# Second Hadamard transform as three elementwise levels and a 128x128 f32 product, last residual on ScalarE and GpSimd

**Trace summary.** One profiled execution on the slowest core, in us unless ns is written; L12 is line 12 of the kernel. 1 busy time (PEld: TensorE's weight loads), 2 busy tenths in 40 slices (PEclk: granted clock), 3 DMA queues, 4 the chain that ended last, 5 costly groups with the idle time before them and its releaser, 6 DMA issues. The chain is left out here.

```text
span 462.6 us, 7493 instructions
## 1 busy us (share of the span) xinstructions
PE 383.4 (83%) x2290; PEld 252.8 (55%) x2306; DVE 331.9 (72%) x865; ACT 258.3 (56%) x482; POOL 152.0 (33%) x161
## 2 busy tenths in 40 slices
PE   2578899999999999999997714778999999989795
PEld 1345455565554665555643302456777777768573
DVE  4374769877779787797877362568889898897742
ACT  1133676456775667756575222555675585755642
POOL 1221345334553335443341111133433333332310
PEclk9776999999999999999998566569999999999998
DMA  8930003000000000000000000000000000000001
GB/s 233 314 118 1 0 2 104 11 13 11 14 0 13 12 13 13 12 2 11 13 13 11 0 1 2 0 0 0 3 13 11 24 11 14 13 12 24 11 25 34
DMA packets 13642, 13.14 MB, mean 28 GB/s; under 512 B 2004, under 2 KB 12884, under 8 KB 13476
## 3 DMA queue, kind: packets, MB, share of 16 engines
q1 hardware_dynamic: 13604, 12.67, 9.1%
HBM read 10.57 MB, written 2.10 MB: 27 GB/s over the span
## 5 line engine op out<-in xcount | busy, mean ns | idle before, releaser
L884 POOL TENSOR_TENSOR c_h_lo<-c_hb,c_h_hi 128x512 fp32r<-128x512 f32 x32 | 40.8, 1274 | 72.0 <-ACT c_h_hi L927 66.7
L1022 PE MATMUL wide<-had,c_h_hi 128*128 128x512 f32 x128 | 54.0, 422 | 7.5 <-ACT c_q2T L938 7.5
L1022 PE MATMUL wide<-had,c_h_lo 128*128 128x512 f32 x128 | 51.2, 400 | 0.0
L1008 PE MATMUL wide<-c_q_T,w_tern_all 128*128 128x256 bf16 x256 | 38.3, 292 | 8.3 <-DVE c_hh L1120 6.9
L296 POOL TENSOR_TENSOR a_qk<-a_rot_c,a_rot_s 128x320 f32<-128x320 f32 x16 | 15.4, 962 | 72.6 <-DVE a_rot_s L677 72.6
L302 POOL TENSOR_TENSOR a_split_q<-a_qk,a_split_q 128x256 fp32r<-128x256 f32 x16 | 33.8, 2111 | 15.3 <-ACT a_split_k L394 15.3
L921 ACT ACTIVATE c_sl<-c_z 128x512 f32<-128x512 f32 x32 | 20.1, 628 | 29.4 <-DVE c_z L1111 29.3
L776 DVE TENSOR_TENSOR x_res<-x_res,bank 128x256 f32<-128x256 f32 x16 | 6.8, 422 | 40.9 <-PE bank L597 36.2
L1008 PEld LDWEIGHTS wide<-c_q_T,w_tern_all 128*128 128x128 bf16 x256 | 24.2, 103 | 20.7 <-DVE c_hh L1120 9.3
L586 PE MATMUL bank<-w_o,a_att 128*128 128x256 f32 x128 | 33.3, 405 | 1.9 <-issue 1.1
L563 PE MATMUL wide<-a_g_diag,a_row_sb 40*128 40x512 f32 x64 | 31.7, 615 | 2.6 <-DVE a_g_diag L696 2.6
(11 more groups left out here) (168 smaller groups left out, 1009.6 us busy)
## 6 DMA issues: line engine op xcount, KB each, us to landing
x_res<-in_x SPq DMA_DIRECT2D x4, 512.0 KB, 6.2
b_vT<-in_ctxT SPq DMA_DIRECT2D x16, 128.0 KB, 2.3
out<-c_yo SPq DMA_DIRECT2D x16, 128.0 KB, 1.7
w_raw_all<-in_wg SPq DMA_DIRECT2D x1, 1024.0 KB, 7.4
w_raw_all<-in_wu SPq DMA_DIRECT2D x1, 1024.0 KB, 9.8
w_raw_all<-in_wd SPq DMA_DIRECT2D x1, 1024.0 KB, 12.3
had_f<-in_h SPq DMA_DIRECT2D x1, 1024.0 KB, 4.9
w_o_raw<-in_Wo SPq DMA_DIRECT2D x4, 128.0 KB, 6.3
```

Source lines behind the costliest of these rows:

```text
L884: nc.gpsimd.tensor_tensor(h_lo[p][:, j::FQ, :], hb[j % 2][:, :].rearrange("c (m t) -> c m t", m=2), h_hi[p][:, j::FQ, :].bitcast(F32), ALU ...
L1008: mm = nc.tensor.matmul(dst[:, m * TOK:(m + 1) * TOK], w[:, k * FF + blk * P:k * FF + blk * P + P], q_T[p][:, k * TOK:(k + 1) * TOK], star ...
L1022: mm = nc.tensor.matmul(wide[:, 1 + i, m * 512:(m + 1) * 512], a[p][:, j + FQ * m, i * P:(i + 1) * P], had512[:, j, :], start=(j == 0 and ...
```

**Starting point.**

| what | value |
|---|---|
| time, median of 3 | 469.18 us (467.71 to 471.06) |
| span of the profiled execution | 462.6 us |
| TensorE busy | 383.4 us (83%) |
| VectorE busy | 331.9 us (72%) |
| ScalarE busy | 258.3 us (56%) |
| GpSimd busy | 152.0 us (33%) |
| feed-forward part | about 277 us to 462.6 us |

**Reference program.**

```python
x = x + attention(layernorm(x), Wq, Wk, Wv, Wo, head_scales)      # x is 16 x 128 x 256
x = x + wkv(time_decay, time_first, layernorm(x), ctx_2048)
x = x + ffn(layernorm(x), w_gate, w_up, w_down)

def act_quant(x):        # per token, 8 bits
    scale = 127.0 / clip(max(abs(x), axis=-1), EPS)
    return clip(round(x * scale), -128, 127) / scale
def h_bitlinear(x, w):   # fwht: normalized Walsh-Hadamard transform; weight_quant: ternary times one scale
    return einsum('bsh,oh->bso', act_quant(fwht(x)), weight_quant(w))
def ffn(h, w_gate, w_up, w_down):                                 # 256 -> 1024 -> 256
    return h_bitlinear(silu(h_bitlinear(h, w_gate)) * h_bitlinear(h, w_up), w_down)
```

**Modification.** The second Hadamard transform keeps its first level on VectorE, now written to `h1`. Two more levels become additions and subtractions of 128x512 on GpSimd (`h2`, `h3`; eight for each pair), and the remaining seven levels are one product of each 128x128 tile with a 128x128 f32 Hadamard matrix, 16 products of 128x128 by 128x128 for each pair, without high and low parts. The product with silu is written in place in PSUM (first half) and to `hs` (second half), so that the first level reads one operand from PSUM and one from SBUF; `up` alternates between two PSUM places. The residual is a scaled copy out of PSUM on ScalarE (`sd`) and an addition on GpSimd. The first half changes too: x is turned without normalisation, the mean is taken off after the first Hadamard (it falls in one column only), the deviation goes into the scales, and the quantised rows are turned in f32 without a bf16 copy. The pipeline has five stages (a to e), and the order of work within a round is new on every engine. In the attention part the 1 MB load of the 512-wide matrix and its copy on VectorE are gone.

```diff
-        had512 = sb("had512", [P, FQ, 512], F32R)
+        had128 = sb("had128", [P, P])
...
-                    if f is None and m is not None and b is not None:
-
-                        dve.wait_ge(s_ffc, 2 * 16)
-                        nc.vector.tensor_copy(had512[:, :, :].rearrange("p a b -> p (a b)"), had_f[:, :]).then_inc(s_cst, 1)
...
-                    nc.gpsimd.tensor_tensor(h_lo[p][:, j::FQ, :], hb[j % 2][:, :].rearrange("c (m t) -> c m t", m=2),
-                                            h_hi[p][:, j::FQ, :].bitcast(F32), ALU.subtract).then_inc(D["lo"], 1)
...
+                def level2(u, p, q, s):
+
+                    need(pool, D["bf"], 8 * u + 4 * (q + 1))
+                    need(pool, d_l3[s], 2 * u)
+                    nc.gpsimd.tensor_tensor(h2[:, q, s, :], h1[:, q, :], h1[:, q + 2, :],
+                                            ALU.subtract if s else ALU.add).then_inc(d_l2[q][s], 1)
+
+                def level3(u, p, s, o):
...
+                    nc.gpsimd.tensor_tensor(h3[p][:, s, o, :], h2[:, 0, s, :], h2[:, 1, s, :],
+                                            ALU.subtract if o else ALU.add).then_inc(d_l3[s], 1)
...
+                def residual(u, p, i):
+
+                    need(pool, d_sd[i], u + 1)
+                    need(pool, s_y[i], 16 * u)
+                    nc.gpsimd.tensor_tensor(yo[i][:, :], sd[i][:, :], x_res[:, 2 * u + i, :], ALU.add).then_inc(d_yo[i], 1)
...
+                def body(a, b, c, d, e):
+                    if a is not None:
+                        deviation(*a)
+                    if c is not None:
+                        level2(*c, 1, 0)
+                        level3(*c, 0, 0)
+                        level3(*c, 0, 1)
+                    if a is not None:
+                        diagonals(*a)
+                    if c is not None:
+                        level3(*c, 1, 0)
+                        level3(*c, 1, 1)
+                    if b is not None:
+                        level2(*b, 0, 0)
+                        level2(*b, 1, 1)
+                    if e is not None:
+                        residual(*e, 0)
+                    if b is not None:
+                        level2(*b, 0, 1)
+                    if e is not None:
+                        residual(*e, 1)
...
-                    nc.scalar.copy(h_hi[p][:, j::FQ, :], hb[j % 2][:, :].rearrange("c (m t) -> c m t", m=2)).then_inc(D["hi"], 1)
...
+                def scaled_down(u, p, i):
...
+                    nc.scalar.activation(sd[i][:, :], down[i], ACT.Identity, scale=os_[p][:, i:i + 1]).then_inc(d_sd[i], 1)
...
-                    for j in (2 * half, 2 * half + 1):
-                        for m in range(2):
-                            for part, a in enumerate((h_hi, h_lo)):
-                                mm = nc.tensor.matmul(wide[:, 1 + i, m * 512:(m + 1) * 512],
-                                                      a[p][:, j + FQ * m, i * P:(i + 1) * P], had512[:, j, :],
-                                                      start=(j == 0 and part == 0), stop=(j == FQ - 1 and part == 1))
...
+                def hadamard(u, p, i, s):
+
+                    need(pe, d_l3[s], 2 * (u + 1))
+                    need(pe, d_sd[i], u)
+                    for o in range(2):
                         for m in range(2):
+                            blk = 4 * m + 2 * s + o
+                            mm = nc.tensor.matmul(wide[:, 1 + i, blk * P:(blk + 1) * P],
+                                                  h3[p][:, s, o, m * TOK + i * P:m * TOK + (i + 1) * P], had128[:, :],
+                                                  start=True, stop=True)
+                    mm.then_inc(d_had[i], 1)
...
+                    nc.vector.tensor_tensor(here[:, 0:TOK], here[:, 0:TOK], sl[j % 2][:, 0:TOK], ALU.mult).then_inc(D["hp"], 1)
+                    nc.vector.tensor_tensor(hs[j % 2][:, :], here[:, TOK:2 * TOK], sl[j % 2][:, TOK:2 * TOK], ALU.mult).then_inc(D["hp"], 1)
+
+                def level1(u, p, j):
...
+                    nc.vector.tensor_tensor(h1[:, k, 0:TOK], here[:, 0:TOK], hs[j % 2][:, :], ALU.add).then_inc(D["bf"], 1)
+                    nc.vector.tensor_tensor(h1[:, k, TOK:2 * TOK], here[:, 0:TOK], hs[j % 2][:, :], ALU.subtract).then_inc(D["bf"], 1)
...
-                    nc.vector.scalar_tensor_tensor(out=yo[i][:, :], in0=down[i], scalar=os_[p][:, i:i + 1],
-                                                   in1=x_res[:, 2 * u + i, :], op0=ALU.mult, op1=ALU.add).then_inc(D["yo"], 1)
...
+                def body(a, b, c, d, e):
+                    if c is not None:
+                        level1(*c, 3)
+                    if b is not None:
+                        gated(*b, 0)
+                    if a is not None:
+                        moments(*a)
+                    if b is not None:
+                        gated(*b, 1)
+                    if a is not None:
+                        statistics(*a)
+                    if b is not None:
+                        hidden(*b, 0)
+                        hidden(*b, 1)
+                    if e is not None:
+                        largest(*e, 0)
+                        largest_clip(*e, 0)
+                    if b is not None:
+                        gated(*b, 2)
+                    if e is not None:
+                        inverse2(*e, 0)
+                        steps2(*e, 0)
+                    if b is not None:
+                        level1(*b, 0)
+                        level1(*b, 1)
+                    if a is not None:
+                        centre(*a)
+                        extent(*a)
+                        extent_clip(*a)
+                        inverse(*a)
+                        steps(*a)
+                    if b is not None:
+                        gated(*b, 3)
+                    if e is not None:
+                        largest(*e, 1)
+                        out_scale(*e, 0)
+                        largest_clip(*e, 1)
+                        inverse2(*e, 1)
+                        steps2(*e, 1)
+                    if b is not None:
+                        hidden(*b, 2)
+                    if a is not None:
+                        factor(*a)
+                    if b is not None:
+                        level1(*b, 2)
+                        hidden(*b, 3)
+                    if e is not None:
+                        out_scale(*e, 1)
+                pipeline(dve, NP, 5, NP, body)
...
-        "h512": (h512 / 32.0).astype(np.float32),
+        "h128": (had[:P, :P] / 32.0).astype(np.float32),
```

More of the change, by code:

```diff
@@ L265, in _ @@
                 sp.dma_start(had256[:, :, :], t["h256"].rearrange("(k p) n -> p k n", p=P)).then_inc(s_ffc, 16)
[L266 to L270, removed]
+                sp.dma_start(had128[:, :], t["h128"]).then_inc(s_ffc, 16)
+                for u in range(2, NB):
+                    load(u, u % 2)
             def diagonal(p):
@@ L817, in decoder_layer @@
         TOK = 2 * P
+        STEPS = (0, 2, 1, 3)
         with ExitStack() as ph:
@@ L869, in _ @@
             def _(sp):
-                with sp.Fori(0, NP) as u:
+                for u in range(NP):
                     for i in range(2):
-                        sp.wait_ge(D["yo"], 2 * u + i + 1)
+                        sp.wait_ge(d_yo[i], u + 1)
                         sp.dma_start(out[2 * u + i, :, :], yo[i][:, :]).then_inc(s_y[i], 16)
@@ L917, in _, with rows_of_x, quantised @@
                 act.wait_ge(s_rnd, 1)
+                def rows_of_x(u, p):
+                    need(act, D["t"], u + 1)
+                    need(act, D["hx"], u - 1)
+                    nc.scalar.copy(x3T[p][:, :], turn[:, :]).then_inc(D["x3T"], 1)
+                def quantised(u, p, i):
+                    need(act, D["qs"], u + 1)
+                    need(act, D["tq"], u - 1)
+                    nc.scalar.activation(qm[p][:, i * C:(i + 1) * C], hx[:, i * C:(i + 1) * C], ACT.Identity,
+                                         scale=qs[p][:, i:i + 1], bias=round_c[:, :]).then_inc(D["qm"], 1)
@@ L918, in silu, with turned, scale_rows @@
+                def turned(u, p):
+                    need(act, D["tq"], u + 1)
+                    need(act, D["u"], 4 * (u - 1))
+                    nc.scalar.activation(q_T[p][:, :], turn[:, :], ACT.Identity, bias=round_n[:, :]).then_inc(D["qT"], 1)
+                def scale_rows(u, p):
+                    need(act, D["ts"], u + 1)
+                    need(act, D["z"], 4 * (u - 1))
+                    nc.scalar.copy(s_row[p][:, :], turn_s).then_inc(D["srow"], 1)
                 def silu(u, p, j):
@@ L997, in _, with turn_x @@
+                pipeline(act, NP, 5, NP, body)
             @block.tensor
             def _(pe):
-                def gate_up(u, p, j):
+                pe.wait_ge(s_ffc, 2 * 16)
+                def turn_x(u, p):
+                    need(pe, D["srow"], u)
+                    for k in range(KC):
+                        for i in range(2):
```

(38 more changed lines are left out.)

468 lines of the change are left out of this document (184 added, 284 removed).

**Forecast.** TensorE was taken to set the feed-forward pace, VectorE close behind. Full rounds save 6.5 us, start 4, attention part 1 to 2, drain costs 5: about 7 us, so 469.2 becomes 462 us, range 448 to 474.

**Outcome.** New time over old: 0.952, so faster.

The kernel after takes 446.23 us (median of 4 runs, 444.27 to 449.39) beside 470.12 us (467.71 to 472.23) for the kernel before on the same chip: a ratio of 0.952, with a 95% interval of 0.946 to 0.958. The profiled execution has a span of 444.4 us.

What follows compares the result with a forecast made beforehand.

Steps and rivals of the forecast that it cites:

- TensorE sets the pace, and loses 8 us for 2 to 3.5 us: Feed-forward pair: TensorE limits the old kernel; 32 products, about 8 us, give way to 16 f32 products of 2 to 3.5 us.
- VectorE's own work is about 15.5 us: Feed-forward pair: VectorE keeps nearly all its work, losing the residual (about 0.5 us twice) and small operations, leaving about 15.5 us.
- 2 to 3 us for GpSimd's interference and gaps: Feed-forward round: allowance for small VectorE operations beside busy GpSimd and for gaps, giving a pace of 17.5 to 18.5 us.
- The strongest way to the other side: Nearly every small VectorE operation waits out a 1.27 us GpSimd addition: pace 20 us and more, 476 us; slower by over 1%: 0.22.
- Six full rounds: Feed-forward part: six rounds at the new pace of about 18 us save about 6.5 us.
- The start is shorter by some 4 us: Start of the feed-forward part: some 4 us saved, as the turn of x no longer waits for the normalisation.
- The fifth stage lengthens the drain by 5 us: End of the feed-forward pipeline: the added fifth stage costs some 5 us in the drain.
- 1 to 2 us from the load and copy that went away in the attention part: End of the attention part: dropping the large matrix's load and copy gives back 1 to 2 us.

**Why the prediction was wrong.**

It forecast 462 us, 448 to 474 us, and a faster kernel; measured were 446 us. The direction was right and the gain was three times as large as forecast. All of it is in the feed-forward part, which took 22.0 us less (185.3 to 163.3 us), where the terms of the forecast for that part come to 5.5 us: 6.5 us from the full rounds and 4 us from the start, less 5 us for the drain.

The main cause of the measured gain has two parts. In the full rounds (19.09 to 15.92 us for a pair), TensorE's Hadamard products went from 7.5 to 3.6 us, and VectorE, which now sets the round, has only 13.9 us of work of its own and 1.7 us of waits. With the new products made twice, so that TensorE has its old load, the round went back to 19.47 us and the whole kernel to 0.999 of the time before. In the rounds that fill the pipeline (51.85 to 38.81 us for the first three), x is turned before its deviation is known. The old kernel with this alone, its normalisation left out, took 45.6 us for these rounds.

The step that failed most is the start, put at 4 us, where the first three rounds gave 13.0 us; then the fifth stage, put at a loss of 5 us, which lost 0.2 us; then the full rounds, put at 6.5 us, where three of them gave 9.15 us, as VectorE's own work was put 1.6 us too high. These three misses are 9.0, 4.8 and 2.65 us, which is the 16.5 us between 5.5 and 22.0. Term by term:

- **"TensorE sets the pace, and loses 8 us for 2 to 3.5 us" of each pair: right in kind, slightly off in size.** The new products took 3.6 us and TensorE's busy time fell from 17.8 to 14.8 us, where 13 to 14 us were forecast. That this relief is needed was shown by making the new products twice: the full round went back to 19.47 us and the whole kernel to 0.999 of the time before (0.988 to 1.010). That it isn't enough was shown too: the old kernel with the same relief alone (half of its Hadamard products left out) went only from 19.09 to 18.00 us a round. Its chain of waits is a loop through VectorE, ScalarE, GpSimd and TensorE, in which no single engine is full.
- **"VectorE's own work is about 15.5 us": too much by 1.6 us. This is the largest part of what put the pace at 18 us in place of 15.9.** The trace after has 15.6 us of VectorE busy time, of which 1.7 us is waiting for GpSimd, so 13.9 us of its own. The old busy time had the same two things in it, work and waits, and they were not taken apart before the sum: in an old round one addition took 1.45 us beside 0.42 us for its like, and the factor of 128x2, which met another GpSimd operation, 0.68 us beside 0.22 us when it waits for nothing, about 1.5 us together. Moreover, the 17.46 us that the forecast read for VectorE belong to a stretch of 20.00 us; a round of 19.09 us had 16.56 us. Less the waits and 0.95 us for the residual that is 14.1 us, close to the 13.9 us measured.
- **"2 to 3 us for GpSimd's interference and gaps": right at its lower end.** It was 1.7 us of waiting and 0.3 us of idle time. With GpSimd's additions cut from 512 to 32 columns (one run) the round fell by 1.66 us, to 14.25 us: this waiting is in the pace. The strongest way to the other side, that small operations wait for whole additions, happened to two operations of each round and not to ten. What kept the large additions free is their PSUM operand: with both operands in SBUF they took 0.69 us in place of 0.41 us, the full round 18.3 us in place of 15.9, and the feed-forward part 16.9 us more.
- **"Six full rounds": too many, and here luck helped.** With eight pairs there are five rounds at the full pace in the old pipeline of four stages and four in the new one of five, the last pair's own among them. Six rounds at the 3.2 us that each really gained would have been 19 us. The pace was put too high and the rounds too many, and the two errors partly cancel in the term of 6.5 us.
- **"The start is shorter by some 4 us": it was 13.0 us in the first three rounds.** The forecast took the shorter chain (x turned before the deviation is known) off once, at the very start, and for the first round that is about right (16.33 to 13.18 us). But the saving came again in the second. In the old kernel with x turned raw, the first three rounds were shorter by 3.6, 2.1 and 0.5 us, 6.3 us in all; in the new kernel with the old copy put back ahead of the turn they were longer by 3.4, 2.5 and 4.8 us, 10.7 us in all. So the shorter chain is worth 6.3 us in the old order, and up to 10.7 us in the new one. The rest isn't split. One place for up and the old order around it make these rounds 6.4 us longer, both operands of the additions in SBUF 3.2 us. And the third round, which gave 6.3 of the 13.0 us, has less to do: in the kernel after the second Hadamard product and the second quantisation start two rounds later, and TensorE was busy for 8.5 us of it where it had been 17.2 us. So a part of these 6.3 us is work put off to the end and no saving; no run shows how much.
- **The clock is in these rounds too.** The granted clock of the first three was 0.60, 0.60 and 0.93 before and 0.63, 0.80 and 0.87 after; with x turned raw in the old kernel the second had 0.73, and with the old copy in the new kernel the third had 0.70. Shorter waits and a higher clock came together in the second round, and no run held one of them fixed, so what each gave there stays open.
- **"The fifth stage lengthens the drain by 5 us": 7.7 us, and the fourth round gave 7.5 us before.** Work left the third and fourth round and came back at the end, and only one side of it was in the sum.
- **"1 to 2 us from the load and copy that went away in the attention part": not seen.** The feed-forward part began at 277.3, 279.2 and 282.9 us in three profiles with the old attention part and at 279.0 to 285.5 us in seven with the new one. That scatter is larger than the term.
- **The residual's move to ScalarE and GpSimd gave little.** Back on VectorE it made the round 16.31 us in place of 15.92, and the time 0.968 of before in place of 0.952, with intervals that just meet: its 0.95 us of work came back, but GpSimd had less to do and VectorE waited less for it.

What stays open: the effects of the single parts on the full round, put back one at a time, are 3.55 us (TensorE's work), 2.4 us (PSUM operand), 0.4 us (residual) and 4.3 us (one place for up with the old order around it; that round ran at a granted clock of 0.92). They add up to far more than the 3.2 us that the whole change gave, as each of them alone makes another engine or loop the limit. How much of the 3.2 us "belongs" to each has therefore no single answer. What the runs show is that TensorE's relief, the PSUM operand, and the second place for up together with the new order are all needed for the round of 15.92 us; place and order weren't measured apart.

**What to carry to other kernels.**

In a software pipeline with few units, write down fill, full rounds and drain from the trace as three sums before pricing a change. A shorter chain through one unit can count again in every filling round that is set by waits (3.6 us in the first here, 2.1 in the second, 0.5 in the third), and a stage more moves work from the fill into the drain. When several engines are nearly full and tied in a loop, relieving one gives less than its relief: here 1.1 of 3.3 us, with VectorE still idle for 1.5 us of the round. Ask how much of an engine's busy time is waiting, by comparing an operation's length beside and without the other engine. If work is moved to GpSimd, an operand in PSUM kept VectorE's large additions clear of it here (0.41 us in place of 0.69 us); then look at the small ones.

**What the runs showed of the hardware.**

- Not every small VectorE operation waits for GpSimd. Beside GpSimd additions the factor of 128x2 took up to 1.22 us (0.22 us alone) and the scale of 128x1 from two SBUF tensors 0.86 us (0.16 us alone). The 16 reciprocals and the 16 clips of 128x1 in the feed-forward part took at most 0.165 and 0.214 us, though GpSimd was busy for four fifths of a full round; a clip:

```profile
357.88 0.21 DVE L1235 TENSOR_SCALAR c_r<-c_am,c_fac 128x1 f32<-128x1 f32 x1
```

- TensorE's busy time in the profile isn't a fixed amount for fixed work: the same products were busy 14.78 us in a round of 15.92 us, 14.03 us in one of 14.27 us, and 15.88 us in one of 20.21 us whose granted clock was 0.92. Taken as a floor it put the round without GpSimd's waits at 14.8 us or more; 14.25 us was measured.
- The drain hangs on TensorE's products: with the Hadamard products made twice it grew from 64.8 to 82.3 us (80 products more in it, 17.6 us at 0.22 us each), and with half of the old products left out it fell from 57.1 to 52.4 us.
- The granted clock was low in the first rounds of the feed-forward part: before, 0.60 in the first two, of 16.3 and 17.1 us, in which TensorE was busy for 8.1 and 12.6 us, and 1.00 in rounds of 19.09 us in which it was busy for 17.8 us. Eight products of the first Hadamard transform took 3.57 us in the first round of the kernel before and 1.73 us at 1.00.
